# Four one-hots of the message pass, moved from between the node sums to two places ahead of and among them

## The edit

Two of the four one-hots of a step stand directly behind the four scalings, ahead of the wait for the squares and of the bias additions. The other two stand behind the first and the second node sum, and the second of these signals `sel_ready`. Behind the third and fourth node sum stands a second link of the chain in the one-hot's place, so that all ten links are taken by then. Number and size of the operations stay the same.

```diff
                     last.then_inc(z_free, 1)
+                    def choice(c):
+                        return v.tensor_scalar(cols(sel[b], c), iota, loc[:, bass.ds(q * 4 + c, 1)], None, ALU.is_equal)
+
+                    choice(0)
+                    choice(1)
                     chain = iter(())
                     if inside(q + 1):
                         dve.wait_ge(squares, q + 2)
...
                             add_sum(1 - b, c, pair[0][:, :], 2).then_inc(sum_stored, 1)
                         take(chain)
-                        one = v.tensor_scalar(cols(sel[b], c), iota, loc[:, bass.ds(q * 4 + c, 1)], None, ALU.is_equal)
+                        if c == 0:
+                            choice(2)
+                        elif c == 1:
+                            choice(3).then_inc(sel_ready, 1)
+                        else:
+                            take(chain)
                         if inside(q - 1):
                             dve.wait_ge(sum_stored, 4 * (q - 1) + c + 1)
-                    one.then_inc(sel_ready, 1)
                     if inside(q - 1):
                         dve.sem_inc(sums_added)
```

## The computation

```python
row, col = (edge_index[0], edge_index[1])
msg_in = jnp.concatenate([x[row], edge_attr], axis=-1)
h = msg_in @ W1 + b1
h = jax.nn.gelu(_layernorm(h, g1, be1), approximate=False)   # 200,000 x 256
msg = h @ W2 + b2
agg = jax.ops.segment_sum(msg, col, num_segments=x.shape[0])
```

## Where the time went without the edit

| | |
|---|---|
| time, median of 3 runs | 17990.65 us (17979.29 to 17991.45) |
| profiled execution, its own time | 17989.88 us |
| span of its trace | 17988.1 us |
| message pass: first to last scaling (L1609) | 3178.2 to 5995.5 us, 1664 scalings |
| 4800 to 5400 us: VectorE busy | 538.70 of 600 us |
| 4800 to 5400 us: TensorE matmuls busy | 526.26 of 600 us |
| 4800 to 5400 us: GpSimd busy | 434.43 of 600 us |
| 4800 to 5400 us: ScalarE busy | 265.53 of 600 us |

### Profiler output for the unedited kernel

How to read it: one execution, slowest core, us unless ns; L and a number is a source line. 1 busy time by engine, 2 the same in 40 slices (tenths; PEclk the granted TensorE clock), 3 DMA queues, 4 the chain that set the end, 5 groups by cost and what they waited for, 6 DMA issues and landing times. The chain is left out here.

```text
span 17988.1 us, 257664 instructions
## 1 busy us (share of the span) xinstructions
PE 10876.0 (60%) x55629; PEld 8569.4 (48%) x55629; DVE 10827.8 (60%) x39352; ACT 2575.9 (14%) x6436; POOL 12619.2 (70%) x13124
## 2 busy tenths in 40 slices
PE   3444454888888438888777775344446777644444
PEld 1111110777777325555566665333335666633333
DVE  7767796888888777777544445444445444344444
ACT  0000000444444214444300000000000000000000
POOL 4777677677777727777777777677755777767775
PEclk7555555999999769999855555555555555555555
DMA  3111110233333211222322224222232222322224
GB/s 118 37 40 37 38 43 25 85 89 88 89 88 89 46 40 50 50 50 50 60 52 52 52 52 74 60 52 52 52 56 63 52 52 52 50 59 52 52 52 70
DMA packets 912575, 1045.38 MB, mean 58 GB/s; under 512 B 451104, under 2 KB 720296, under 8 KB 909602
## 3 DMA queue, kind: packets, MB, share of 16 engines
q0 software_dynamic: 446464, 793.91, 19.6%
q1 hardware_dynamic: 463586, 242.56, 4.8%
q10 hardware_dynamic: 2240, 6.40, 0.1%
HBM read 909.11 MB, written 132.86 MB: 58 GB/s over the span
## 5 line engine op out<-in xcount | busy, mean ns | idle before, releaser
L1525 DVE TENSOR_TENSOR acc<-acc,pair 128x128 f32 (+1 forms) x9984 | 3304.0, 331 | 4822.7 <-PE pair L973 3558.6
L973 PE MATMUL pair<-work 128*128 128x128 f32 x16640 | 3891.3, 408 | 3814.0 <-DMA work<-h_rows,idx 1673.0
L670 POOL DMA_INDIRECT work<-h_rows,idx x4992 | 4750.0, 952 | 1998.4 <-issue 1254.7
L973 PEld LDWEIGHTS pair<-work 128*128 128x128 f32 x16640 | 3368.1, 300 | 4102.1 <-issue 3476.5
L1514 DVE TENSOR_SCALAR work<-consts,loc 128x128 f32<-128x128 f32 x8320 | 1867.2, 299 | 865.1 <-DVE acc L1525 851.4
L670 POOL DMA_INDIRECT work<-l3a_rows,idx x1664 | 1576.5, 947 | 753.9 <-issue 389.8
L656 POOL DMA_INDIRECT work<-tab_p,idx x1664 | 1624.2, 976 | 676.0 <-issue 562.1
L636 POOL DMA_INDIRECT rec_d<-work,small x1568 | 1523.3, 971 | 682.5 <-issue 660.9
L670 POOL DMA_INDIRECT work<-l3b_rows,idx x1664 | 1578.2, 948 | 595.1 <-issue 389.8
L1009 PE MATMUL pair<-work,rel 128*128 128x512 bf16 x4992 | 1150.2, 380 | 0.0
L1111 PE MATMUL pair<-w1b,work 128*128 128x256 f32 x3328 | 1022.5, 389 | 164.0 <-ACT work L749 96.5
(11 more groups left out here) (257 smaller groups left out, 14043.0 us busy)
## 6 DMA issues: line engine op xcount, KB each, us to landing
work<-h_rows,idx POOLq DMA_INDIRECT x4992, 2.5
rec_d<-acc SPq DMA_DIRECT2D x8, 3762.0 KB, 44.8
acc<-rec_d SPq DMA_DIRECT2D x13, 2304.0 KB
work<-rec_d SPq DMA_DIRECT2D x208, 144.0 KB, 2.4
work<-tab_p,idx POOLq DMA_INDIRECT x1664
work<-l3a_rows,idx POOLq DMA_INDIRECT x1664, 2.6
work<-l3b_rows,idx POOLq DMA_INDIRECT x1664, 2.5
rec_d<-work,small POOLq DMA_INDIRECT x1568
```

What stands on the lines that cost most here:

```text
L670: pool.indirect_dma_start(out=ring_128[:, slot, :], out_offset=None, in_=TABLES[n][:, :], in_offset=bass.IndirectOffsetOnAxis(ap=idx[:, t: ...
L973: last = mm(pair[h][:, at + c * P:at + (c + 1) * P], ring_128[:, slot + c, :], cols(sel_p[s], c), start=True, stop=True)
L1525: return v.tensor_tensor(dst, dst, srcv, ALU.add)
```

## Forecast, written ahead of the run

The prediction took the length of VectorE's own sequence to bound the message pass. Its terms, 0.22 - 0.31 = -0.09 us a step, gave -37 us over 416 steps: 17954 us, range 17915 to 17998 us.

## Measured

Change in run time: +0.25%.

The changed kernel takes 18037.11 us (18034.78 to 18041.26) against 17992.32 us in the same comparison: a ratio of 1.0025, with a 95% interval of 1.0018 to 1.0033. It is slower by some 45 us, where a gain of 37 us was forecast. The profiled execution has a span of 18036.1 us, 48.0 us more than the one before.

A forecast was written before the change was run, and what follows sets the result against it.

The forecast's parts named there:

- What bounds the stretch: Message pass: VectorE's own sequence sets the pace, pausing only for its register load; an earlier one-hot signal is worth nothing.
- Two one-hots behind the scalings cost 0.22 us a step: Behind the scalings: two one-hots of 0.20 us cover 0.18 us of waiting, so bias additions come 0.22 us later.
- 0.31 us less between the last node sum and link nine: At the fourth node sum: one link and one one-hot fall out ahead of the last two links, 0.31 us less.
- At the third a link of 0.20 us stands in the one-hot's slot of 0.20 us: no change: At the third node sum: a link replaces the one-hot in a slot of equal length, no change.
- The two last links, 0.39 us together up to the next scaling, stay as they are: End of VectorE's step: the last two links up to the next scaling keep their 0.39 us together.
- The gain of 37 us from the one-hots: Message pass, whole change: net -0.09 us a step, -37 us over 416 steps; faster was given 0.46.
- The stated way to a slower kernel: Bare pairs of links expose 0.20 us more, last node sum signalled later: +0.11 us a step, +46 us, 18037 us; slower 0.12.

## Afterwards

### Why the prediction was wrong

**The main cause.** The change took the one-hot away from behind the fourth node sum, and with it most of the cover of a wait and a signal. Ahead, VectorE's queue computed the value of the wait for that sum while the sum ran, and waited and signalled `sums_added` while the one-hot ran. Now the two last links of the chain come first, and the value, the wait and the signal stand bare between the tenth link and the next scaling. That distance grew from 0.700 to 0.846 us in the mean (0.19 to 0.38 us in a plain step; it grew less where a register load or the loop's end follows): 0.146 us times 416 steps is 61 us. Moving only that wait and that signal to the same place in the kernel before, with all four one-hots where they were, made it 45.8 us slower (18010.31 against 17964.56 us); taking them out of that place in the changed kernel, with the wait between the two last links and the signal behind the next step's first scaling, made it 22.6 us faster than the kernel before (17941.97 us).

**What bounds the stretch: right.** The prediction took VectorE's sequence as the pace-maker and the one-hots' earlier signal as worth nothing. In 1200 us of the message pass of the changed kernel the profile lists no wait of VectorE for another engine. With the signal given still later TensorE waited 180.6 us for it there instead of 117.9 us, and that was the fastest kernel of all. The prediction had VectorE pause for its register load alone; in the kernel before it also pauses at the loop's end, in every fourth step, some 0.68 us from link ten to the scalings.

**Two one-hots behind the scalings cost 0.22 us a step: about right.** The first link starts 0.192 us later. The changed kernel shows another 0.049 us up to the first node sum, 20 us in all, which is missing (-0.002 us) with the signal behind the scaling; what makes it wasn't tried.

**0.31 us less between the last node sum and link nine: right.** It was 0.302 us, from 0.641 to 0.339. But 0.041 us of it came from the signal and not from the one-hot: with the wait and the signal alone moved away and the one-hot left, the distance was 0.600 us. The two links after it stand 0.190 instead of 0.215 us apart.

**"At the third a link of 0.20 us stands in the one-hot's slot of 0.20 us: no change": a little wrong.** From the first to the fourth sum it takes 0.055 us more, 23 us in all, where nothing was forecast. A sum starts 0.20 us behind a one-hot's start, and in the timeline after, 0.12 us behind the bare second link; but that link comes 0.19 us behind the first, where the one-hot came 0.07 us behind it.

**"The two last links, 0.39 us together up to the next scaling, stay as they are": the step that failed.** The links did stay; what stood around them did not. Link nine, link ten and the next scaling stood 0.39 us apart from end to end in a plain step, and stand 0.57 us apart after. The prediction counted operations of the engine and left out two entries of the queue that the diff moves relative to them: the value of the wait, and the wait together with the signal. They don't count as busy, and the diff doesn't touch their lines: it only drains the chain of links ahead of them, so that the leftover links come to stand before instead of behind them.

**The gain of 37 us from the one-hots: not shown.** With the wait and the signal behind the last link in both, the kernel with the one-hots moved and the one without lay 44.8 and 45.8 us over the kernel before, each on its own chip and to some 15 us, with 6.885 and 6.879 us a step: there their move brought nothing that shows. So of the 82 us between the forecast and the measured time the signal's place makes some 46 us by itself, and the gain that did not come the rest. The 22.6 us won with the signal behind the scaling belong to both changes together, since the signal was not free in the kernel before either (the 0.041 us above are 17 us over 416 steps). The kernel before with the signal in that place was not run, so what the one-hots' move brings by itself there stays open. Even that kernel falls short of the forecast by 14 us; the 0.055 us among the node sums are 23 us, and the one-hots behind the scalings, cheaper by 0.028 us than forecast, give 12 us back.

**The stated way to a slower kernel** gave 18037 us, the time that was measured, by luck: it laid an extra 0.20 us on the bare pairs of links and counted TensorE's later signal among the harm. The pair at the third node sum cost 0.055 us, and a still later signal showed no cost.

### What to carry to other kernels

When a diff reorders small operations on the engine that sets the pace, list also what its queue does between them (values of waits, waits, signals) and ask of each what ran above it before and what runs above it now. A signal to an engine that has slack can be given directly behind the start of the next long operation: here the kernel with the signal there was 50 us faster than the one with it between two short dependent links. When several places are compared, move one thing at a time: here the signal alone made the loss, and the one-hots alone no gain that shows. An engine's wait that grows in the profile (TensorE's, here) is not a cost as long as the engine that it waits for goes on without a pause.

### What the runs showed of the hardware that was not expected

A wait and a signal of VectorE that stand behind each other are one record of 21 ns in the trace, but cost more where nothing runs above it. With that record between two dependent links, these started 0.310 us apart. With the signal given elsewhere, and the wait on the record that computes the next wait's value, it was 0.208 us: 0.10 us for 21 recorded ns. With neither the wait nor the signal between them it was 0.190 us.

In the start times of the trace, in the mean of the plain steps of the changed kernel, the next entry of the queue follows 0.088 us behind the start of the value's record (40 ns) and 0.108 us behind that of the wait and the signal (21 ns). Together that is 0.196 us, against the 0.18 us by which a plain step's distance from link ten to the scaling grew. In the kernel before, link nine starts 0.186 us behind the start of the record of the wait and the signal, and came 0.041 us sooner once it was moved away: one 0.28 us one-hot above it did not cover it in full.

The Trainium skill, "Perfetto Trace Analysis", section "Sequencer-only Instruction (DRAIN, etc)", says that the profiler reports only the execution of such an instruction, and that its wait and the propagation of its signal stay out of the profile. This case's runs agree: 21 ns are recorded and 0.10 us go by; how those divide between the wait and the signal, no run here shows.
